# Quarter masks, one turn back for two quads of heads, and a ring of banks that holds scores only

**Trace summary.** How to read it: one execution, slowest core, us unless ns; L and a number is a source line. 1 busy time by engine, 2 the same in 40 slices (tenths; PEclk the granted TensorE clock), 3 DMA queues, 4 the chain that set the end, 5 groups by cost and what they waited for, 6 DMA issues and landing times.

```text
span 1374.4 us, 31733 instructions
## 1 busy us (share of the span) xinstructions
PE 1138.8 (83%) x8356; PEld 648.6 (47%) x8356; DVE 831.2 (60%) x2106; ACT 792.0 (58%) x1366; POOL 662.8 (48%) x1408
## 2 busy tenths in 40 slices
PE   3779999999999999998686675555799999999875
PEld 2623333333333333332454343233688888888732
DVE  8577777777777777783685455321344444444436
ACT  3647777777777777766454353321566666666515
POOL 3035666656666666643024544444255555555525
PEclk9879999999999999998778878766899999999988
DMA  7713333333333333320722322322222222222165
GB/s 208 152 48 87 87 86 92 93 91 86 91 90 87 91 93 93 93 60 3 223 80 79 89 76 79 108 64 68 56 62 62 62 62 62 61 58 66 47 210 162
DMA packets 163949, 122.63 MB, mean 89 GB/s; under 512 B 33083, under 2 KB 156018, under 8 KB 163698
## 3 DMA queue, kind: packets, MB, share of 16 engines
q1 hardware_dynamic: 152658, 101.60, 27.4%
q0 software_dynamic: 8960, 18.50, 4.1%
q10 hardware_dynamic: 2272, 1.85, 0.5%
HBM read 65.82 MB, written 56.87 MB: 89 GB/s over the span
## 4 chain that ended last, share of the span: by engine, by line
PE 69%; DVE 13%; another core or an unknown queue 6%; issue 5%; ACT 4%; DMA 1%; ACTq 1%; POOL 0%; SPq 0%; DVEq 0%; POOLq 0%
PE ps L1130 12%; DVE maxima L1411 8%; PE ps L1071 8%; PE ps L1267 7%; PE ps L1268 7%; PE ps L1279 7%; PE ps L1100 5%; PE ps L1077 5%; PE ps L1062 2%; PE ps L1301 2%; PE ps L1208 2%; PE ps L1189 1%; PE ps L1210 1%; PE ps L1255 1%
## 5 line engine op out<-in xcount | busy, mean ns | idle before, releaser
L1411 DVE TENSOR_REDUCE maxima<-ps 128x8 f32<-128x1024 f32 x320 | 391.3, 1225 | 122.9 <-PE ps L1071 112.2
L841 ACT ACTIVATE pT_area<-ps 128x1024 f32<-128x1024 f32 x320 | 327.6, 1024 | 131.7 <-PE ps L1100 130.8
L641 POOL TENSOR_SCALAR_AFFINE_SELECT pT_area<-pT_area 128x256 f32<-128x256 f32 (+1 forms) x448 | 190.5, 439 | 153.1 <-ACT pT_area L841 151.1
L746 POOL DMA_INDIRECT ys_dram<-quad_area,place_cur x152 | 145.9, 960 | 166.6 <-issue 151.8
L1644 DVE SCALAR_TENSOR_TENSOR quad_area<-ps,be_cur,xnT 128x256 f32<-128x256 f32 x228 | 103.5, 481 | 152.8 <-ACT xnT L947 93.0
L1130 PE MATMUL ps<-pT_area,quad_area 128*32 128x512 f32 (+3 forms) x2048 | 193.1, 451 | 0.0
L1267 PE MATMUL ps<-quad_area 128*128 128x256 f32 x456 | 137.0, 382 | 1.3 <-ACT quad_area L939 1.3
L1268 PE MATMUL ps<-quad_area 128*128 128x256 f32 x456 | 136.6, 381 | 0.0
L729 POOL DMA_INDIRECT xs_dram<-row_area,idx_cur x64 | 61.5, 961 | 151.8 <-issue 79.2
L1100 PE MATMUL ps<-quad_area 64*128 64x512 bf16 (+3 forms) x1024 | 126.2, 305 | 3.6 <-DVE maxima L1411 1.4
L1071 PE MATMUL ps<-quad_area 61*128 61x128 bf16 (+2 forms) x1792 | 127.8, 246 | 1.3 <-DVE maxima L1411 1.2
(11 more groups left out here) (213 smaller groups left out, 1690.2 us busy)
## 6 DMA issues: line engine op xcount, KB each, us to landing
qk_dram<-split_area SPq DMA_DIRECT2D x192, 128.0 KB, 2.4
quad_area<-qk_dram SPq DMA_DIRECT2D x256, 96.0 KB, 2.4
row_area<-xs_dram SPq DMA_DIRECT2D x76, 130.0 KB
pT_area<-ys_dram SPq DMA_DIRECT2D x16, 512.0 KB, 5.0
pT_area<-in_L_ffn_We SPq DMA_DIRECT2D x12, 384.0 KB, 8.0
xn_dram<-v_all SPq DMA_DIRECT2D x16, 256.0 KB
row_area<-xn_dram SPq DMA_DIRECT2D x16, 256.0 KB
outT_area<-xn_dram SPq DMA_DIRECT2D x16, 256.0 KB
```

Source lines behind the costliest of these rows:

```text
L641: return pool.affine_select(out=blocks, in_=blocks, compare_op=ALU.is_ge, fill=0.0, base=0, pattern=[[0, count], [1, P]], channel_multipli ...
L746: pool.indirect_dma_start(ys_dram, at, ys[:, ns % 2, h, :], None).then_inc(s_yst[ns % 2], 16)
L841: act.activation(pT[:, gs % 2, n, :], ps[:, bank:bank + 2, :].rearrange("p a b -> p (a b)"), ACT.Exp).then_inc(s_exp, 1)
L1411: dve.tensor_reduce(to, ps[:, bank:bank + 2, :].rearrange("p a (j k) -> p a j k", k=P), AX, ALU.max).then_inc(s_mxf, 1)
```

**Timings so far.**

- Time, median of 3: 1381.85 us (1374.55 to 1383.52)
- Profiled execution: 1376.13 us, span 1374.4 us
- TensorE matmul (PE): 1138.8 us busy, 83% of the span
- VectorE (DVE): 831.2 us, 60%
- ScalarE (ACT): 792.0 us, 58%
- GpSimd (POOL): 662.8 us, 48%
- Chain that ended last: PE 69%, DVE 13%, ACT 4%
- Reductions of the maxima, L1411: x320, 391.3 us, mean 1225 ns
- Exponentials, L841: x320, 327.6 us, mean 1024 ns
- Masks, L1077: x256, 79.3 us, mean 392 ns

**Task.**

```python
# attention: 16 heads of dim 8, q/k/v through a latent of 32
q, k, v = (x_ln @ w_lat @ w_heads).reshape(16, 512, 16, 8).transpose(0, 2, 1, 3)   # for each of q, k, v
att = einsum('bhqd,bhkd->bhqk', q, k) / sqrt(8)
att = where(tril, att, -inf)
att = softmax(att, axis=-1)
y = einsum('bhqk,bhkd->bhqd', att, v) -> (16, 512, 128)
x = x + layernorm(y @ w_proj + b_proj)
# feed-forward
x = x + layernorm(shared_geglu(layernorm(x)) + top2_of_12_experts(layernorm(x)))
```

**Modification.** Four things are done to the quad loop. The ring holds only the ten score entries (and the projections); the fill-in entry "gap" goes. The mask of 128 x 128 for each bank becomes two matmuls of 64 rows and 64 columns of the array; the second bank uses a mask whose halves of rows are exchanged, so that the four matmuls of a pair stand on four different quarters. The products of an even quad and of the odd one after it accumulate in one bank: the values of the odd quad stand 16 columns further in the 32 of a head. One copy on ScalarE, one turn back (four transposes, written into the products' own bank) and one normalise serve both quads, in odd steps; the normalise moves from before the third to before the fifth reduction. The turn of the maxima is written into a products' bank that is free at that time, and is issued after the second score by key. Some waits of TensorE become instructions of their own (wait_apart).

```diff
 FIRST, LAST = -2, QUADS + 1
 UNITS = 5
 RING = 3
-ITEMS = (("max", 0), ("exp", 0), ("max", 1), ("exp", 1), ("turn_back", 0), ("max_rows", 0),
-         ("max", 2), ("exp", 2), ("max", 3), ("exp", 3), ("max", 4), ("exp", 4))
+ITEMS = tuple((kind, n) for n in range(UNITS) for kind in ("max", "exp"))
 AHEAD = {"max": 2, "exp": 0, "max_rows": 1, "turn_back": -2}
-EXTRA_ITEMS = {0: (("project", 0),), 1: (("project", 1),), 2: (("gap", 0),)}
+EXTRA_ITEMS = {0: (("project", 0),), 1: (("project", 1),)}
 DIAGONALS = (0, 2, 1, 3)
 PV_BANKS = (6, 7)
 PRODUCTS = {("exp", 0): (2, 3), ("exp", 2): (1, 0), ("exp", 3): (1, 1), ("exp", 4): (1, 2)}
 LAST_READ = (0, 3, 0, 3, 2)
+QUAD_AT = (0, 16)
 EARLY = 2
...
 def present(kind, gs):
 
-    if kind == "gap":
-        return False
     if kind == "project":
         return projects(gs)
+    if kind == "turn_back" and gs % 2 == 0:
+        return False
     return 0 <= gs + AHEAD[kind] < QUADS
...
+
+
+def rows_bank(gs):
+
+    return PV_BANKS[(gs if gs % 2 == 0 else gs - 3) // 2 % 2]
 
 
...
             chain(pool.memset(maxima[:], -HUGE))
-            pool.memset(v_cur[:, :, :, :, HD:HD + 1], 1.0)
+            for q in range(4):
+                pool.memset(v_cur[:, q, :, :, QUAD_AT[q % 2] + HD:QUAD_AT[q % 2] + HD + 1], 1.0)
             pool.wait_ge(s_ident, 1)
 
             chain(pool.affine_select(out=before[:], in_=before[:], compare_op=ALU.is_gt, fill=0.0, base=0,
                                      pattern=[[1, P]], channel_multiplier=-1))
             pool.tensor_copy(iota_f[:], iota_i[:])
 
-            pool.affine_select(out=mask_q[:], in_=mask_q[:], compare_op=ALU.is_ge, fill=MASKED, base=0,
-                               pattern=[[-1, P]], channel_multiplier=1)
+            chain(pool.affine_select(out=mask_q[:], in_=mask_q[:], compare_op=ALU.is_ge, fill=MASKED, base=0,
+                                     pattern=[[-1, P]], channel_multiplier=1))
+            for half in range(2):
+                part_of = mask_turned[ROWS * half:ROWS * half + ROWS]
+                chain(pool.affine_select(out=part_of, in_=part_of, compare_op=ALU.is_ge, fill=MASKED, base=ROWS * (1 - half),
+                                         pattern=[[-1, P]], channel_multiplier=1))
             pool.tensor_copy(before_bf[:], before[:])
             pool.tensor_copy(ident_bf[:], ident[:]).then_inc(s_const, 1)
...
                     src = v_all[:, bass.ds(g + 1 - q, 4), 32 * q:32 * q + 32]
-                pool.tensor_copy(v_cur[:, q, :, :, 0:HD], src.rearrange("p t (h d) -> p t h d", d=HD)).then_inc(s_vcur, 1)
+                pool.tensor_copy(v_cur[:, q, :, :, QUAD_AT[q % 2]:QUAD_AT[q % 2] + HD], src.rearrange("p t (h d) -> p t h d", d=HD)).then_inc(s_vcur, 1)
 
             pool.wait_ge(s_vsb, B)
...
-                    if n == 0 and 0 <= gs - 2 < QUADS:
-
+                    if n == 0 and present("turn_back", gs):
+
+                        pair = (gs - 3) // 2 % 2
                         act.wait_ge(s_pv, NT * (g - 1))
-                        ge(act, s_tb, g - 3)
-                        act.activation(outT[:, gs % 2, :], ps[:, PV_BANKS[gs % 2], :], ACT.Copy).then_inc(s_outT, 1)
+                        ge(act, s_tb, g - 5)
+                        act.activation(outT[:, pair, :], ps[:, PV_BANKS[pair], :], ACT.Copy).then_inc(s_outT, 2)
                     if n == 1 and present("max_rows", gs):
 
                         act.wait_ge(s_tm, g + 2)
                         if gs - 1 >= 0:
                             slot = (gs - 1) % 4
                             act.wait_ge(s_m[slot], 8 * (g - 1 - slot) + 32)
-                        act.activation(mT_sb[:, (gs + 1) % 2, :], ps[0:48, pair_at(gs, "max_rows", 0), 0:64].bitcast(BF16),
+                        act.activation(mT_sb[:, (gs + 1) % 2, :], ps[0:48, rows_bank(gs), 0:64].bitcast(BF16),
                                        ACT.Copy).then_inc(s_mT, 1)
                 if gs % 4 < 2 and projects(gs):
                     copy_rows(gs, g, gs % 4)
...
                 def score(rg, head, at, qt, keys, first, closes):
                     return pe.matmul(ps[:, bank + rg, at:at + keys], rows(2 * rg + head, 0, qt * P, qt * P + P, slot, ROWS - 3),
                                      rows(2 * rg + head, 1, first, first + keys, slot, ROWS - 3), start=closes is None, stop=closes is not False)
 
                 if u < 2:
-                    rows_q = mask_q[:].rearrange("p (o k) -> p o k", o=1).broadcast_to([P, NT, P])
-                    for rg in range(2):
-                        pe.matmul(ps[:, bank + rg, :], ident_bf[:], rows_q, start=True, stop=False)
+                    rows_q = [m[:].rearrange("p (o k) -> p o k", o=1).broadcast_to([P, NT, P]) for m in (mask_q, mask_turned)]
+                    for half in range(2):
+                        for rg in range(2):
+                            row = slice(ROWS * (half ^ rg), ROWS * (half ^ rg) + ROWS)
+                            pe.matmul(ps[ROWS * half:ROWS * half + ROWS, bank + rg, :], ident_bf[row, row], rows_q[rg][row], start=True, stop=False)
                     for j, qt in enumerate(DIAGONALS):
                         for rg in range(2):
...
-            def turn_maxima(gs, g, bank):
-
+            def turn_maxima(gs, g):
+
+                if gs % 2 == 0:
+                    ge(pe, s_yq, g - 2)
+                else:
+                    ge(pe, s_outT, g - 1)
                 wait_apart(pe, s_msplit, 4 * (g + 2), s_passed)
-                pe.transpose(ps[0:48, bank, 0:64].bitcast(BF16), m_part[:, (gs + 1) % 2].rearrange("p r n x -> p (r n x)"),
+                pe.transpose(ps[0:48, rows_bank(gs), 0:64].bitcast(BF16), m_part[:, (gs + 1) % 2].rearrange("p r n x -> p (r n x)"),
                              ident_bf[:]).then_inc(s_tm, 1)
 
-            def turn_back(gs, g, bank):
+            def turn_back(gs, g):
 
                 pe.wait_ge(s_outT, g - 1)
+                if present("max_rows", gs):
+                    pe.wait_ge(s_mT, g + 2)
+                pair = (gs - 3) // 2 % 2
                 for qt in range(NT):
-                    last = pe.transpose(ps[:, bank, qt * P:(qt + 1) * P], outT[:, gs % 2, qt * P:(qt + 1) * P], ident[:])
-                last.then_inc(s_tb, 1)
+                    last = pe.transpose(ps[:, PV_BANKS[pair], qt * P:(qt + 1) * P], outT[:, pair, qt * P:(qt + 1) * P], ident[:])
+                last.then_inc(s_tb, 2)
 
             def products(gs, g, kb):
 
                 buf, slot = gs % 2, gs % 4
-                bank = PV_BANKS[buf]
+                bank = PV_BANKS[gs // 2 % 2]
                 if kb == 0:
                     pe.wait_ge(s_vcur, g + 1)
-                    ge(pe, s_outT, g - 1)
+                    if gs % 2 == 0:
+                        ge(pe, s_yq, g - 2)
+                        pe.wait_ge(s_mT, g + 2)
                 if kb < 3:
                     pe.wait_ge(s_masked, UNITS * g + 3 + kb)
                 for i in range(4):
@@ -1128,7 +1153,7 @@
                     n, at = ((2 * head, 0), (2 * head + 1, 0), (4, 256 * head), (2 * head + 1, 384))[kb]
                     w = T - kb * P
                     last = pe.matmul(ps[32 * i:32 * i + 32, bank, kb * P:T], v_cur[:, slot, kb, i, :],
-                                     pT[:, buf, n, 512 * rg + at:512 * rg + at + w], start=(kb == 0), stop=(kb == 3))
+                                     pT[:, buf, n, 512 * rg + at:512 * rg + at + w], start=(kb == 0 and gs % 2 == 0), stop=(kb == 3 and gs % 2 == 1))
                 last.then_inc(s_pv, 1)
 
...
                             scores_by_key(gs, g, n, bank)
-                        elif kind == "max_rows":
-                            turn_maxima(gs, g, bank)
-                        elif kind == "project":
+                        else:
                             project(gs, g, n, bank)
-                        else:
-                            turn_back(gs, g, bank)
                     if (kind, n) in PRODUCTS:
                         late, kb = PRODUCTS[kind, n]
                         if 0 <= gs - late < QUADS:
                             products(gs - late, g - late, kb)
+                    if (kind, n) == ("exp", 1) and present("max_rows", gs):
+                        turn_maxima(gs, g)
+                    if (kind, n) == ("exp", 2) and present("turn_back", gs):
+                        turn_back(gs, g)
 
             quad_steps(pe, step)
 
@@ -1421,19 +1446,21 @@
 
             def normalise(gs, g):
 
-                o = ps[:, pair_at(gs, "turn_back", 0), :].rearrange("p (t i r) -> p t i r", t=NT, i=4)
+                o = ps[:, PV_BANKS[(gs - 3) // 2 % 2], :].rearrange("p (t i k r) -> p t i k r", t=NT, i=4, k=2)
+                inverse = rden[:, (gs - 3) // 2 % 2]
                 dve.wait_ge(s_tb, g - 1)
-                dve.reciprocal(rden[:, gs % 2], o[:, :, :, HD]).then_inc(s_rden, 1)
+                dve.reciprocal(inverse, o[:, :, :, :, HD]).then_inc(s_rden, 2)
```

(39 more changed lines are left out.)

**Estimate beforehand.** TensorE was taken to bound the quad loop, 8.8 us per quad. Of 1.3 us removed per quad (masks 0.4, turns 0.9), about 0.5 was to remain: 64 x 0.5 = 32 us, giving 1349 us, range 1324 to 1367.

**After the run.** The kernel now needs 3.1% less time.

The changed kernel takes 1335.44 us (median of 10 runs, 1327.94 to 1342.91) against 1382.51 us of the kernel before on the same chip (10 runs, 1366.76 to 1387.28). The ratio is 0.9686, with a 95% interval of 0.9648 to 0.9723.

A forecast was written before the change was run, and what follows sets the result against it.

The forecast's parts named there:

- The direction: Whole kernel: faster than the kernel before, chance 0.80; within 1% 0.14, slower 0.06.
- The quarter masks overlap: Quad loop's masks on TensorE: four quarter matmuls overlap as the products do, taking about 0.2 of each mask's 0.54 us away.
- the sum: Quad loop: 0.4 us for masks and 0.9 for turns removed per quad, together 1.3, of which about 0.5 remains as gain.
- The feared other side: Quad loop's masks: quarters run one after another, adding 69 us against some 30 from the turns, 1420 us; slower had chance 0.06.
- 1.3 us per quad: TensorE's chain in the quad loop: time removed by masks and turns together, 83 us in 64 quads, less than half expected.
- the 0.4 us counted for the masks: TensorE's chain in the quad loop: two masks per quad, each losing about 0.2 of its 0.54 us.
- the 0.9 us counted for the turns: Second score by key to the maxima's turn: of 1.45 us per quad, the maxima's turn and half a turn back stay.
- the third score by key waits for the second reduction: Quad loop's ring: with no turns between, the third score by key needs the second maximum's bank pair at once; unsized.
- an engine that needs as long per quad as TensorE: VectorE in the quad loop: five reductions of 1.24 us, join and half a normalisation match a TensorE quad of 7.0 us.
- The estimate of 0.5 us per quad: Quad loop: gain left after working through the ring, 64 x 0.5 = 32 us.
- the hold by the shared normalise: Before the fifth reduction: a shared normalisation of about 0.9 us delays the next quad's first score by key about 0.8 us.

**Why the prediction was right, and where its steps failed.**

**The main cause.** The gain is in the quad loop, 39.7 us of a span that is 40.9 us shorter, and three parts make it. The table gives, from one profiled execution of each kernel, the time from the first projection in the loop to that of the 14th batch (52 quads) and the end of the loop, and the ratio of the kernel's time to that of the kernel before beside it:

| turns | masks | turn back | 52 quads, us | loop ends, us | ratio |
|---|---|---|---|---|---|
| in the ring | whole | each quad | 553.78 - 89.48 = 464.3 | 656.1 | 1 |
| in the ring | quarters | each quad | 551.64 - 89.71 = 461.9 | 651.1 | 0.994 |
| products' banks | whole | each quad | 546.53 - 86.94 = 459.6 | 644.3 | 0.993 |
| products' banks | quarters | each quad | 536.72 - 86.94 = 449.8 | 630.4 | 0.984 |
| products' banks | whole | shared | 539.25 - 87.39 = 451.9 | 633.0 | 0.980 |
| products' banks | quarters | shared | 525.74 - 86.70 = 439.0 | 616.5 | 0.969 |

Over the whole loop, taking the turns out of the ring brings 11.8 us by itself, sharing 11 to 14 more, quarter masks 14 to 16.5 more. Over the 52 quads in its middle the ring brings 4.7, sharing 7.7 to 10.7, quarter masks 9.8 to 12.8: what counts most there is work taken off TensorE's queue and off the engines that it waits for, while more than half of the ring's gain lies at the loop's ends. The order matters for the masks: with the turns still in the ring they bring 2.4 us of the middle and 5.0 of the loop, since TensorE then stands idle for longer before its masks and scores by key (12.8 us against 3.8, from 300 to 600 us), mostly behind VectorE's reductions.

**The direction and the range** held: 1349 us was forecast with 1324 to 1367, and 1335.4 was measured. The gain was 47 us by the medians, where 32 to 33 were forecast.

**The quarter masks overlap**, as the sum took it: 0.34 us on the chain instead of 0.54. The Trainium skill, page "TensorEngine Tiling (Array Packing)", section "Tiling Modes", states that the 64 x 64 tiles of the array work independently, and the trace agrees: four matmuls of 512 columns start within 0.01 us of each other and last 0.40 us each. The feared other side, quarters one after another at 1420 us, did not occur. The full 0.2 us x 128 = 26 us would need TensorE to be always the last: putting whole masks back cost 16.5 us of loop.

**Over 1.3 us per quad were counted as removed, 83 us in all, and less than half was forecast.** That held: 39.7 us. In the loop's middle the 0.4 us counted for the masks brought 12.8 / 52 = 0.25 us per quad, and the 0.9 us counted for the turns (4.7 + 7.7) / 52 = 0.24. The rest went into three waits. In even steps the third score by key waits for the second reduction (1.31 us without TensorE on the chain, where the turn of the maxima waited 1.49 us for it before): the forecast named this wait. In odd steps the turn of the maxima goes into a bank that ScalarE must copy first, and the copy stands behind an exponential; from 511.18 to 512.66 us TensorE is not on the chain, and for 0.38 us of that it is idle. The forecast did not have this wait. And VectorE leads where no projection gives it time, from 515.47 to 521.82 us in one pair of steps, as the forecast expected of an engine that needs as long per quad as TensorE.

**The estimate of 0.5 us per quad** came out in the loop's middle: 464.3 - 439.0 = 25.3 us less for 52 quads, or 0.49 per quad. That it fits so closely is partly luck, since the forecast does not write out how 1.3 becomes 0.5, and one of the waits behind it is not in it. What the sum lacked are the ends. Before the first projection 2.8 us are won, and from the last batch's first projection to the loop's end 11.6 us, of which 11 quads at 0.49 explain 5.4. The rest is in the run-out, where no new quads are scored (below).

**The step that failed** is the hold by the shared normalise: its place ahead of the fifth reduction was said to delay the next quad's first score by key by 0.8 us in every second step. The wait is there, but TensorE is idle in it for only 0.39 to 0.43 us, and moving the normalise behind the reduction and the join won 0.29 us per batch of four quads, 0.15 per odd step. (The loop then ended at 617.1 instead of 616.5 us, because the lower clock cost 1.35 us in each of four batches.) More than the place, the sum of VectorE's work counts: with three quarters of the normalise left out, 10.9 us less work, the loop ended 9.3 us earlier. At that rate the whole shared normalise, 0.35 + 0.49 = 0.84 us, costs some 0.7 us per pair of quads (an estimate). So the price was nearly right and its reason for the greater part wrong.

**Still open:** how much of the 47 us by the medians is chance behind the loop. The loop's 39.7 us are one profiled execution of each kernel, and the part behind it varied by up to 27 us among kernels that share its code. Not taken apart are the four transposes and the copy that sharing saves together, and the small changes that came with the ring: the removed fill-in entry and TensorE's waits as instructions of their own.

**What to carry to other kernels.**

When TensorE holds the chain, shortening one of its instructions pays only if the next wait on its queue does not start from something else that is late; here quarter masks brought 5 us of the loop until the turns had left the ring, and 14 to 16.5 after. A result that is small and seldom read should not take an entry in a ring of big buffers: give it a bank that is idle at that time, and share it among several units of work. Once two engines need about the same time per unit, as TensorE and VectorE here, moving work within one of them gains little (0.29 us per batch of four quads for the normalise's place), while taking work off it gains nearly what is taken (9.3 of 10.9 us). And two loops whose ends agree need not agree within: compare the time of one turn of the loop, and look at the granted clock, before a change is said to do nothing.

**What the runs showed of the hardware that was not expected.**

**The clock falls in the run-out of the kernel before.** Its windows of TensorE (length, busy time, granted clock, DMA share, GB/s):

```profile
634.30:636.00 1.70, 1.22 (x7) 0.68 0.00 0
636.00:638.00 2.00, 2.00 (x11) 0.50 0.03 6
638.00:640.00 2.00, 2.00 (x18) 0.50 0.00 0
...
642.00:645.00 3.00, 1.40 (x18) 1.00 0.00 0
645.00:647.00 2.00, 1.90 (x10) 0.54 0.00 0
```

Its timeline at that time:

```profile
634.29 0.63 PE L1114 MATMUL ps<-ident,outT_area 128*128 128x128 f32 x4 [1.02 <-ACT outT_area L847]
635.60 0.61 PE L1100 MATMUL ps<-quad_area 64*128 64x512 bf16 x2 [0.48 <-DVE y_sb L1430]
636.13 1.93 PE L1130 MATMUL ps<-pT_area,quad_area 128*32 128x512 f32 x8
638.54 1.51 PE L1130 MATMUL ps<-pT_area,quad_area 128*32 128x384 f32 x8
```

The timeline of the changed kernel in the same steps:

```profile
603.71 1.07 PE L1155 MATMUL ps<-pT_area,quad_area 128*32 128x512 f32 x8
605.03 0.85 PE L1155 MATMUL ps<-pT_area,quad_area 128*32 128x384 f32 x8
```

After the waits of 1.02 us for the copy and 0.48 us for the normalise the granted clock stands at 0.50, the lower of the two levels (1.2 GHz), and products that take 1.07 and 0.85 us at full clock take 1.93 and 1.51; it happens again from 645 us. In the changed kernel, whose turns do not block the ring there, the clock stays at 1.00 to the loop's end. These two groups of products account for 0.86 + 0.66 us. Over both stretches at the lower level (635.60 to 641 and 645.10 to 649 us) the records of scores and products add up to 10.6 us, where records of the same shapes at full clock add up to 6.4: some 4 us (an estimate). So most of the 6.2 us that the run-out gained beyond 0.49 per quad is the clock, and the missing waits are the rest. The Trainium skill, page "TensorE: Matmul & The Clock Gate", section "Part 1: The HAM clock gate (the "warmup" mystery)", describes these two levels and that activity releases the lower one, with which these rows agree: the clock is back at 1.00 by 642 us, after TensorE had been busy all through the stretch at 0.50.

**The same fall can come in the middle of a loop, in some turns only.** With the normalise behind the fifth reduction the granted clock fell to 0.50 in four batches of 13, each time after a stretch in which TensorE was busy for 0.90 of 2 us. Such a batch took 34.86 us and the others 33.51, so that each fall cost 1.35 us. The batches between them had the same stretch, 0.90 of 2 us, and kept 1.00; what decides between the two no run here shows.

**The loop's end costs VectorE time.** Timeline of the changed kernel at the turn of a batch:

```profile
518.76 0.22 DVE L1443 TENSOR_REDUCE m_neg<-maxima 128x16 f32<-128x64 f32 x1
519.40 3.49 DVE L1436 TENSOR_REDUCE maxima<-ps 128x8 f32<-128x1024 f32 x3 [0.42 <-DVE m_neg L1443]
```

Its chain of waits has the line of the hardware loop in that gap:

```profile
519.17 0.09 DVEq L365
```

So in the two turns of a batch between 466 and 536 us 0.42 us each stand on the chain without any arithmetic.
